# Causal attention loop: maxima issued in lots of two instead of one per gap

## What was changed

The six gaps of a pair no longer get an even share of its units. A table gives the size of each gap's lot by the number of units in the pair: six units are 2, 0, 2, 0, 2, 0, and seven are 2, 0, 2, 1, 2, 0. Two consecutive units lie on opposite halves of TensorE's rows. The number of units in a pair and their order stay; `share_banks`, which gives each unit its bank, goes by the lots.

```diff
 PAIRS = len(KEY_STEPS) // 2
 PAIRS_OF = KEY_TILES // 2
 GAPS = 6
+LOTS = {0: (0,) * 6, 2: (2, 0, 0, 0, 0, 0), 3: (2, 0, 0, 1, 0, 0), 4: (2, 0, 0, 2, 0, 0), 5: (2, 0, 1, 2, 0, 0),
+        6: (2, 0, 2, 0, 2, 0), 7: (2, 0, 2, 1, 2, 0), 8: (2, 0, 2, 2, 2, 0)}
...
 def lots_of(d):
 
-    some = MAX_AT[d]
-    cut = [len(some) * q // GAPS for q in range(GAPS + 1)]
+    some, cut = MAX_AT[d], [0]
+    for lot in LOTS[len(some)]:
+        cut.append(cut[-1] + lot)
     return [some[cut[q]:cut[q + 1]] for q in range(GAPS)]
```

## What the kernel has to compute

```python
qkv = x @ W_attn + b_attn
q, k, v = jnp.split(qkv, 3, axis=-1)
...
attn = jnp.einsum('bhqd,bhkd->bhqk', q, k) / scale
causal_mask = jnp.tril(jnp.ones((T, T))).astype(bool)
attn = jnp.where(causal_mask, attn, jnp.finfo(attn.dtype).min)
attn = jax.nn.softmax(attn, axis=-1)
y = jnp.einsum('bhqk,bhkd->bhqd', attn, v)
y = y.transpose(0, 2, 1, 3).reshape(B, T, C)
return y @ W_proj + b_proj
```

## Baseline

| | |
|---|---|
| median time (3 runs, 698.35 to 700.7) | 700.5 us |
| profiled execution, its time | 697.3 us |
| span of the profiled core (core 4) | 695.5 us |
| spans of the eight cores | 686.1 to 695.5 us |
| PE busy | 645.7 us (93%) |
| DVE busy | 493.0 us (71%) |
| ACT busy | 469.9 us (68%) |
| granted clock of core 4, mean | 0.972 |

### Profiler output for the unedited kernel

How to read it: one execution, slowest core, us unless ns; L and a number is a source line. 1 busy time by engine, 2 the same in 40 slices (tenths; PEclk the granted TensorE clock), 3 DMA queues, 4 the chain that set the end, 5 groups by cost and what they waited for, 6 DMA issues and landing times. The chain is left out here.

```text
span 695.5 us, 16175 instructions; the slowest of 8 cores (686.1 to 695.5 us)
## 1 busy us (share of the span) xinstructions
PE 645.7 (93%) x6005; PEld 438.7 (63%) x6005; DVE 493.0 (71%) x1117; ACT 469.9 (68%) x1264; POOL 220.1 (32%) x162
## 2 busy tenths in 40 slices
PE   3998999989999989999999999999999988998997
PEld 1435888876654368887766886545454535675675
DVE  2897688865648967887758689988888404843843
ACT  1878888977348789997844265565766894654652
POOL 0798266410518903442213362000000001610600
PEclk9999999999999999999999999999999999888888
DMA  4802333335010023332200240000000000231210
GB/s 113 239 0 62 92 89 90 89 78 184 0 31 0 1 85 96 89 91 73 62 0 1 70 126 1 1 1 1 1 2 1 1 1 1 62 96 28 64 33 11
DMA packets 27309, 36.00 MB, mean 52 GB/s; under 512 B 8456, under 2 KB 15712, under 8 KB 26592
## 3 DMA queue, kind: packets, MB, share of 16 engines
q1 hardware_dynamic: 27232, 34.98, 17.9%
HBM read 14.84 MB, written 0.20 MB: 22 GB/s over the span
## 5 line engine op out<-in xcount | busy, mean ns | idle before, releaser
L1935 DVE TENSOR_REDUCE c_mparts<-c_ps 128x1 f32<-128x512 f32 (+2 forms) x192 | 113.4, 651 | 15.6 <-PE c_ps L2168 8.0
L1113 ACT ACTIVATE sS<-ps,mx 128x128 f32<-128x128 f32 x304 | 107.2, 381 | 20.1 <-DVE mx L753 19.9
L2057 ACT ACTIVATE c_ks<-c_ps 128x768 f32<-128x768 f32 (+2 forms) x128 | 92.2, 771 | 36.6 <-PE c_ps L2191 26.3
L566 POOL TENSOR_TENSOR ta<-qk,rc 128x1024 f32<-128x1024 f32 x32 | 75.6, 2363 | 109.3 <-DVE tb L403 92.7
L753 DVE TENSOR_REDUCE mx<-ps 128x4 f32<-128x512 f32 x76 | 49.1, 686 | 46.5 <-PE ps L1317 46.5
L1242 PE MATMUL ps<-wqkv,sS 128*128 128x512 f32 x152 | 75.5, 625 | 5.2 <-DMA qks<-in_k_scale 3.7
L1113 ACT ACTIVATION_READ_ACCUMULATOR sS<-ps,mx 128x1 f32 x304 | 66.7, 219 | 0.0
L2168 PE MATMUL c_ps<-c_kT,c_qmT 64*128 64x512 f32 (+2 forms) x192 | 61.6, 438 | 5.4 <-DVE c_mparts L1935 4.2
L2191 PE MATMUL c_ps<-c_qT,c_kT 64*128 64x384 f32 (+2 forms) x256 | 56.3, 386 | 3.8 <-ACT c_ks L2057 2.7
L1242 PEld LDWEIGHTS ps<-wqkv,sS 128*128 128x128 f32 x152 | 27.9, 198 | 44.0 <-issue 39.0
L504 POOL MEMSET v<- 128x512 f32 x2 | 1.2, 598 | 160.8 <-DVE y_tok L119 160.5
(11 more groups left out here) (205 smaller groups left out, 1532.0 us busy)
## 6 DMA issues: line engine op xcount, KB each, us to landing
vs<-v SPq DMA_DIRECT2D x38, 256.0 KB, 2.4
ve<-v SPq DMA_DIRECT2D x76, 128.0 KB, 2.4
wqkv<-in_wqkv SPq DMA_DIRECT2D x4, 768.0 KB, 5.1
rc<-in_rope_cc SPq DMA_DIRECT2D x2, 1024.0 KB, 10.4
rs<-in_rope_s SPq DMA_DIRECT2D x2, 1024.0 KB, 12.9
w<-in_w SPq DMA_DIRECT2D x4, 341.0 KB
x_tok<-in_x SPq DMA_DIRECT2D x4, 256.0 KB, 9.5
ta<-in_local_mask SPq DMA_DIRECT2D x1, 1024.0 KB, 7.0
```

What stands on the lines that cost most here:

```text
L566: nc.gpsimd.tensor_tensor(by_head(ta[:, i % 2]), by_head(qk[:, i]), rc[:, i].rearrange("p z a d -> p z (a d)").rearrange("p z (o d) -> p z ...
L1113: nc.scalar.activation(prob[:, slot(i), s, :], ps[:, score_bank(i, z), j * P:(j + 1) * P], ACT.Exp, bias=mx[:, p, s:s + 1], accum_out=rsum ...
L1935: nc.vector.tensor_reduce(mparts[:, n % 2, HG * j + h, part:part + 1], ps[:, MAX_BANK[unit], 0:width], AX_X, ALU.max).then_inc(S["c_max"], 1)
L2057: nc.scalar.activation(pr[:, step % 4, 2 * pair:2 * pair + 2, off:], ps[:, room:room + 2, off:QW], ACT.Exp, scale=float(D2) ** -0.5).then_ ...
```

## Timing with the edit

The edit hardly moved the run time (+0.50%).

| | before | changed |
|---|---|---|
| median time | 700.0 us (20 runs) | 703.1 us (20 runs) |
| ratio to before, 95% interval | | 1.0050 [1.0035, 1.0065] |
| profiled execution, its time | 697.3 us | 702.1 us |
| spans of the eight cores | 686.1 to 695.5 us | 689.2 to 700.3 us |

The forecast was 696.0 us in 690.0 to 702.5; the time fell out of the range, on the other side.

What follows compares the result with a forecast made beforehand. VectorE was taken to set the pace in pairs 0 to 21, with TensorE in lockstep and 13.6 us idle; a third of that, 4.5 us, won gives 700.5 - 4.5 = 696.0 us, range 690.0 to 702.5.

Steps and rivals of the forecast that it cites:

- Where it acts: Pairs 0 to 21 of the causal loop: VectorE sets the pace, and at most its 13.6 us of idle time can be won.
- what a lot of two lets VectorE hold: Ahead of each weighing, two maxima (1.37 us of work) would be queued instead of one, winning 4.5 us.
- The stretches with two banks: Where jobs hold bank 7, a weighing of 0.78 us runs VectorE dry; two maxima queue 1.37 us of work ahead.
- The rival it named: A lot's second maximum blocks TensorE's queue, the score behind comes late: 6 us lost, near 705 us; chance of slower 0.15.
- What follows on behind the loop: Behind pair 21, the ScalarE-paced exponential stage starts earlier by the 4.5 us won, and the tail follows it.

## Review

### Why the prediction was wrong

In this section the loop is the causal attention's, 32 pairs of key tiles long. A maximum is one matmul on TensorE into a PSUM bank, from which VectorE then reduces it; a weighing is the product of exponentials and values for one key tile. Pairs 0 to 5 have seven maxima, pairs 6 to 21 have six, and a lot is the number of maxima issued one behind another in one of the six gaps of a pair.

**Where it acts: right in the main.** It said that VectorE sets the pace of the part of the loop with maxima (busy for 86 of 100 us), that no work changes, and that only VectorE's idle time can move. On a core at full clock VectorE was busy for 86.1 us before and 86.3 after, and its idle time moved, from 14.0 to 16.1 us up to pair 22. But the 13.6 us of idle time that it took as what could be won were too high a ceiling: TensorE is shown busy for 94.2 of those 100.1 us, and in pairs 10 to 13 for all of 16.7 us, where VectorE was busy for 15.1. It also took six maxima as 4.1 us of a pair of 4.5 us, from 685 ns for each; back to back one starts every 0.62 us (nine in 5.63 us), so six take 3.8 us.

**The step that failed: what a lot of two lets VectorE hold.** The prediction said that today one maximum (0.69 us of VectorE's work) stands ready ahead of each weighing, and with lots of two it would be two, 1.37 us, so that a third of 13.6 us of idle time, 4.5 us, would be won. None was won; 1.7 us of the loop were lost. The maxima that can wait for VectorE are capped by the PSUM banks that the program gives them, three or two, before and after; issuing two in a row raises nothing there. What the lots do set is how evenly the maxima lie between the weighings, which take TensorE 0.78 us each. In a pair of six, one maximum in every gap puts three between each weighing and the next. Lots of two put four and two. In the stretch of two, 1.73 us long, VectorE has about 1.3 us of work and stands (0.61, 0.45, 0.19 us one behind another from pair 10 on, where it was 0.48, 0.30, 0.17); in the stretch of four, 2.49 us long, TensorE waits for a bank, 0.21 us, and the weighing behind it comes later.

**The main cause of the measured outcome** is this uneven supply of maxima to VectorE in the pairs of six: 1.7 us of the loop (132.0 us instead of 130.3 from the first to the last exponential, at full clock). With the new lots in the six-unit pairs alone the loop took 132.2 us, so all of it comes from there. A kernel with one single lot of two, placed so that four and two maxima lie between weighings, had the changed kernel's waits (0.61, 0.44, 0.17 us) and 17.3 us for pairs 10 to 13 (changed 17.2, before 16.7); from VectorE's first maximum of pair 10 to the last exponential it took 85.1 us (changed 84.7, before 82.8). Another with one single lot of two, placed so that three maxima lie between all weighings, had the old waits, 16.7 us and 83.2 us. In the first of these two the stretch with two banks also lies one maximum later, into pair 10; but pairs 11 and 12, which have three banks in every kernel, took 8.2 us in it as in the changed kernel, against 7.7 before and 7.8 with the even supply. Moving only one maximum, from behind the first score to ahead of it, kept the share at three and still cost 1.0 us: score and weighing then pass without a maximum between them. Both can be read as spacing, which no run tests by itself, and the two parts done alone cost 1.0 and 1.7 us and together 1.9, so they don't add.

**The stretches with two banks: no gain.** The prediction said that the old order runs VectorE dry where a job holds the third bank, and that two maxima ahead of a weighing would bridge it. The old order did: VectorE was idle for 4.0 of 19.4 us in pairs 6 to 9. The new one did too. Worked out from the two traces, from the end of one pair's last maximum to the end of the next pair's, VectorE's idle time in pair 6 fell, from 1.1 to 0.1 us, and in pair 9 from 1.3 to 0.8; but in pairs 7 and 8 it rose from 1.6 to 2.0 and from 0.1 to 1.4 us. The long wait after the change, and the two it replaced (VectorE's timeline after, then before):

```profile
481.56 1.29 DVE L1938 TENSOR_REDUCE c_mparts<-c_ps 128x1 f32<-128x512 f32 x2 [1.76 <-PE c_ps L2171]
```

```profile
479.41 0.69 DVE L1935 TENSOR_REDUCE c_mparts<-c_ps 128x1 f32<-128x512 f32 x1 [0.91 <-PE c_ps L2168]
480.53 1.29 DVE L1935 TENSOR_REDUCE c_mparts<-c_ps 128x1 f32<-128x512 f32 x2 [0.43 <-PE c_ps L2168]
```

Pairs 6 to 9 took 19.4 us in both orders, and pairs 14 to 17 took 0.6 us more. A wait removed in one pair came back in the next.

**The rival it named: right sign, half of the mechanism.** It feared that the second maximum of a lot would block TensorE's queue, that the score behind it would come late, and that 12.7 us of waits for exponentials would grow by half, for 705 us. A maximum that waits for its bank and holds what stands behind it is there, as told above, but what it holds is a weighing. Waits of scores for exponentials fell, from 12.7 to 9.4 us. The waits of TensorE's weight loads for VectorE stayed, 23.2 and 23.3 us. What grew was VectorE's wait for TensorE, 13.1 to 14.8 us over the same part of the loop.

**What follows on behind the loop: right.** From the last exponential to the end core 4 took 118.0 us before (577.5 to 695.5) and 118.0 after (580.1 to 698.1). What the loop loses, the kernel loses.

**What stays open.** The loop's 1.7 to 1.8 us are 0.26% of the time, and the first measurement was 0.50% with an interval of 0.35 to 0.65%. The changed kernel timed again, in five rounds, gave 0.31% with 0.14 to 0.48%, and cores at full clock 1.8 us more than before. So the order can explain all of the second measurement and half of the first. The rest may be the halved clock at the start of the loop: it struck four of eight cores in one profile of the changed kernel and seven of eight in another, and one of eight in the profile before, and a core so struck lost up to 3.9 us. But kernels whose pairs 0 to 5 were those of before had it at the loop's start in 0 to 3 of 8 cores, and six idle matmuls in the gap of pair 0 left it in two; that the change brings it on is not shown.

The clock also fell in another place, pairs 6 to 9. With the old pairs 0 to 5 and four and two maxima between weighings behind them, 13 of the 24 profiled cores of three kernels stood at half clock there for 3.4 to 20.5 us. With three and three it was none of 24, and in three profiles with the changed pairs 0 to 5 none of 24 either. So an uneven order may bring such falls on; each kernel has one or two profiles, and nothing here shows how.

Three things about the cause are open too. In pairs 0 to 5 the change also made the supply less even, five and two maxima between weighings in place of three and four, and cost nothing there (28.1 us after, 28.3 before); why is not known. Each maximum is one matmul on half of TensorE's rows and each score unit two, so with four and two maxima eight and six of them lie between weighings, with three and three it is seven and seven: no run separates the even count from the uneven supply. And in the pairs with two banks one lot of two costs 0.3 us in four pairs even with an even supply (19.7 and 19.1 us, before 19.4 and 18.8), and no run takes that apart.

### What to carry to other kernels

Where one engine feeds another through a few buffers, the buffers cap what can be stored ahead; issuing in larger lots adds nothing to that cap and can make the supply uneven. Count the items that the consumer gets between each two long instructions of the producer, and compare the consumer's time for them with the length of that stretch. Here an order with equal counts beat one with larger lots in the pairs of six maxima (16.7 against 17.2 us for four pairs) and made no difference in those of seven. Before counting the consumer's idle time as a gain, look at the producer's: here it was busy for nearly all of the same stretch. And when a measured difference is a few tenths of a per cent, compare cores at the same clock, stretch by stretch, before reading the medians.

### What the runs showed of the hardware

The timelines repeat to about 0.1 us over a loop of 130 us from core to core and run to run while the clock is 1.00: 132.0 to 132.2 us on all such cores with the new six-unit lots. All larger differences in that length between cores of one kernel were of the clock. VectorE's reduction of a 128x512 maximum takes 0.69 us by itself, and back to back one starts every 0.62 us (nine in 5.63 us). TensorE's granted clock has a level of 0.50 (the 1.2 GHz level) that came for 3.4 to 13.7 us at the loop's start and for up to 20.5 us in pairs 6 to 9, on some cores and not on others with the same program; 10.2 us of it cost 3.9 us of the loop. A level of 0.81 held in the last stage on cores 0, 1, 4 and 5 before, which costs about 8 us: from the last exponential to the end core 4 took 118.0 us and core 2 109.6. The Trainium skill, "TensorE: Matmul & The Clock Gate", section "Seeing it yourself", tells of a limiter that takes a whole die to 13/16 of the clock when three of its cores run dense matmuls. The level agrees, 0.81; that the whole die goes does not hold here, since cores 2 and 3 stood at 0.98 and 0.99 beside cores 0 and 1 at 0.81 in the profile before.
